# Top-k attention: where the masks are applied, and how the score rows are fed

**Profiler page.** One profiled execution on the slowest core, in us unless ns is written; L12 is line 12 of the kernel. 1 busy time (PEld: TensorE's weight loads), 2 busy tenths in 40 slices (PEclk: granted clock), 3 DMA queues, 4 the chain that ended last, 5 costly groups with the idle time before them and its releaser, 6 DMA issues.

```text
span 11703.6 us, 151199 instructions
## 1 busy us (share of the span) xinstructions
PE 8326.0 (71%) x39528; PEld 3039.3 (26%) x39528; DVE 7408.8 (63%) x12675; ACT 5440.6 (46%) x7132; POOL 3380.1 (29%) x1519
## 2 busy tenths in 40 slices
PE   9889984236988998424698899842369889984236
PEld 3222222133322222213332222221333222222133
DVE  5367756774537775677453777567745377757774
ACT  2335545762233554576223455457622345545762
POOL 4635440000463544000046354400004635440000
PEclk8989996567898999666789899965678889996667
DMA  0000000000000000000000000000000000000000
GB/s 21 11 12 1 1 1 0 0 1 0 15 11 12 1 1 1 0 0 1 0 15 12 11 1 1 1 1 0 1 3 12 13 10 1 1 1 1 0 1 8
DMA packets 20500, 54.21 MB, mean 5 GB/s; under 512 B 6304, under 2 KB 6304, under 8 KB 18592
## 3 DMA queue, kind: packets, MB, share of 16 engines
q1 hardware_dynamic: 10656, 33.14, 0.9%
q10 hardware_dynamic: 9216, 12.60, 0.5%
HBM read 12.16 MB, written 8.39 MB: 2 GB/s over the span
## 4 chain that ended last, share of the span: by engine, by line
PE 61%; DVE 14%; issue 13%; ACT 5%; POOL 3%; DVEq 2%; ACTq 2%; DMA 1%; POOLq 0%; SPq 0%; PEldq 0%
PE PS L322 17%; PE PS L343 9%; PE PS L351 6%; DVE SM L1027 5%; PE PS L592 4%; ACT ARENA L856 3%; PE PS L307 3%; PE PS L583 2%; POOL ARENA L967 2%; PE PS L308 2%; DVE ARENA L1289 2%; PE PS L314 1%; PE PS L315 1%; PE PS L403 1%; PE PS L690 1%
## 5 line engine op out<-in xcount | busy, mean ns | idle before, releaser
L1027 DVE TENSOR_REDUCE SM<-PS 128x1 f32<-128x512 f32 x5120 | 3397.8, 688 | 1564.6 <-PE PS L343 955.5
L715 ACT ACTIVATE ARENA<-PS 128x1024 f32<-128x1024 f32 x2560 | 2615.3, 1023 | 3242.6 <-PE PS L351 1946.1
L991 POOL TENSOR_TENSOR ARENA<-ARENA 128x1024 f32<-128x1024 f32 x896 | 2112.7, 2358 | 2379.1 <-ACT ARENA L715 1837.1
L343 PE MATMUL PS<-ARENA 96*128 96x512 f16 x4096 | 1607.7, 404 | 325.5 <-DVE SM L1027 250.1
L322 PE MATMUL PS<-ARENA 128*32 128x512 f32 (+1 forms) x10240 | 1662.4, 615 | 68.2 <-ACT ARENA L715 61.1
L573 PE MATMUL PS<-K,SM 128*1 128x1 f32 x32 | 3.0, 164 | 2011.2 <-DVE SM L1318 2011.2
L967 POOL TENSOR_TENSOR ARENA<-ARENA 128x1024 f32<-128x1024 f32 x480 | 1128.1, 2350 | 1044.4 <-ACT ARENA L715 1020.7
L1001 POOL COPY ARENA<-X 128x512 f32<-128x512 f32 x32 | 19.4, 613 | 4399.7 <-DVEq L269 4266.7
L351 PE MATMUL PS<-ARENA 98*128 (+1 forms) x4096 | 1242.8, 386 | 7.6 <-DVE ARENA L1042 3.5
L856 ACT ACTIVATE ARENA<-ARENA 128x1024 f16<-128x1024 f32 x864 | 979.3, 1135 | 258.6 <-DVE ARENA L1269 181.4
L343 PEld LDWEIGHTS PS<-ARENA 96*128 (+1 forms) x4096 | 376.1, 97 | 2163.5 <-issue 1786.4
(11 more groups left out here) (258 smaller groups left out, 9897.0 us busy)
## 6 DMA issues: line engine op xcount, KB each, us to landing
ARENA<-XIN SPq DMA_DIRECT2D x192, 64.0 KB, 2.1
ARENA<-XIN ACTq DMA_DIRECT2D x192, 64.0 KB, 2.1
XIN<-x_dram SPq DMA_DIRECT2D x4, 2048.0 KB, 12.9
out_dram<-X SPq DMA_DIRECT2D x4, 2048.0 KB, 8.1
W<-weights_dram SPq DMA_DIRECT2D x1, 2211.5 KB, 8.1
K<-consts_dram SPq DMA_DIRECT2D x1, 1472.0 KB, 11.2
```

Of the source, the lines that this page charges most:

```text
L343: return mm(PS[:, t % 2, :], QS[h][0:96, bass.ds(col + r * BLK, BLK)], KS[h][0:96, chunk(m)], start=True, stop=True)
L715: go(P[s % 4].rearrange("p (i n) -> p i n", i=2), PS[:, 2 + 2 * (s % 2):4 + 2 * (s % 2), :], ACT.Exp, scale=scale).then_inc(L.p_ready, 1)
L991: nc.gpsimd.tensor_tensor(PSUMS[j % 3], P[2 * j % 4], P[(2 * j + 1) % 4], ALU.add).then_inc(L1.p_summed, 1)
L1027: v.tensor_reduce(MX[:, t // 8, t % 8:t % 8 + 1], PS[:, t % 2, :], AX.X, ALU.max).then_inc(L.tile_free, 1)
```

**Timings so far.**

| What | Value |
|---|---|
| Median of three runs | 11,723.59 us |
| Lowest, highest | 11,721.57, 11,728.18 us |
| The profiled execution's own time | 11,705.15 us |
| Its span in the profile | 11,703.6 us |
| PE busy | 8,326.0 us (71%) |
| VectorE (DVE) busy | 7,408.8 us (63%) |
| ScalarE (ACT) busy | 5,440.6 us (46%) |
| GpSimd (POOL) busy | 3,380.1 us (29%) |
| Granted TensorE clock, mean of the span | 0.827 of full speed |

**Task.**

```python
q = _l2norm(q)
k = _l2norm(k)
attn = jnp.einsum('bhnd,bhmd->bhnm', q, k) * scale
k_num = max(int(N * K_RATIO), 1)          # 512 of 1024
_, idx = jax.lax.top_k(attn, k_num)
mask = jnp.zeros(flat_attn.shape, dtype=bool).at[rows, idx.reshape(-1, k_num)].set(True)
attn = jnp.where(mask.reshape(attn.shape), attn, jnp.float32(-1000000000.0))
attn = jax.nn.softmax(attn, axis=-1)
out = jnp.einsum('bhnm,bhmd->bhnd', attn, v)
```

**Modification.** The fourth phase is taken apart. A pair's thresholds become two more rows (96 and 97) of the query operand, against rows of ones of the key operand. A second set of score matmuls, now with keys on the partitions, then gives score minus threshold. ScalarE takes the exponential of it, and VectorE multiplies it by (score minus threshold >= 0). No transpose is left. This is issued for pair r-1 inside the six counting rounds of pair r, three tiles a round (`EXPS`); the last pair has it alone. ScalarE counts ten tiles and VectorE six in most of these rounds. The sum of a row's probabilities comes from a column of ones among the values, and a matmul with `zsel` spreads it over the rows ahead of the division. The values are summed in two halves (even and odd key blocks), which `take_rows` and `add_halves` add.

The search has one set of 16 sign passes in place of two. It counts against the midpoint of the fourth and fifth of the eight scores below the pivot (`FOUR`), group by group (`FOURS`). The cut is taken midway between the two scores on either side of it (the kernel works with their sum, twice the cut). The score rows use four pairs of PSUM banks in place of two. The next pair's heads are split into parts inside this search, in buffers of their own. The barriers between the phases are gone.

```diff
-        QS2 = [area(64 + 2 * i, 2, FP16) for i in range(2)]
-        PT2 = area(116, 8).rearrange("p (s n) -> p s n", s=2)
+        QS2 = [[area(64 + 4 * n + 2 * i, 2, FP16) for i in range(2)] for n in range(2)]
+        P2 = [area(108 + 4 * i, 4) for i in range(4)]
...
+        def by_dve(r, e):
+            return 6 if r >= 1 and e >= 1 else 7
+        FOURS = (0, 4, 8, 12, 15, 16)
+        EXPS = [range(3 * e, min(3 * e + 3, 16)) for e in range(6)]
...
@@ TensorE, score rows @@
-                            last = mm(PS[:, 4 + 2 * (t % 2) + m, :], QS2[t // 8][0:96, t % 8 * BLK:(t % 8 + 1) * BLK],
+                            last = mm(PS[:, (4 + 2 * t) % 8 + m, :], QS2[r % 2][t // 8][0:96, t % 8 * BLK:(t % 8 + 1) * BLK],
...
@@ TensorE, masks @@
-                                last = nc.tensor.transpose(PS[:, 2 * (t % 2) + j // 4, (j % 4) * BLK:(j % 4 + 1) * BLK],
-                                                           SROW[:, t, j * BLK:(j + 1) * BLK], k("ident"))
+                def rows_by_key(r):
+                    for d in range(18):
+                        if d < 16:
+                            i, j = d // 8, d % 8
+                            if d == 0:
+                                pe.wait_ge(cut_placed, b * 4 + (r + 1))
+                            if d >= 3:
+                                pe.wait_ge(p2_made, b * 64 + (16 * r + d - 2))
+                            for m in range(2):
+                                last = mm(PS[:, 2 + 2 * (d % 3) + m, :], KS2[r % 2][i][0:98, j * BLK:(j + 1) * BLK],
+                                          QS2[r % 2][i][0:98, chunk(m)], start=True, stop=True)
                             last.then_inc(x2_made, 1)
+                        if d % 2 == 1 and d >= 3:
+                            i, j = (d - 2) // 8, (d - 2) % 8
+                            pe.wait_ge(p2_made, b * 64 + (16 * r + d - 1))
+                            for n in range(2):
+                                for m in range(2):
+                                    at = 64 * n + 32 * m
+                                    last = mm(PS[at:at + 32, i, :], VT2[:, j - 1 + n, 2 * r + i, :],
+                                              P2[(d - 3 + n) % 4][:, chunk(m)], start=(j == 1), stop=(j == 7))
                             last.then_inc(pv2_done, 1)
...
@@ ScalarE, rounds of counting @@
+                    for e in range(EVALS - 1):
+                        if r < 4:
+                            act.wait_ge(mid_ready, b * (4 * EVALS) + (EVALS * r + e + 1))
+                            for t in range(by_dve(r, e), 16):
+                                signs(t, MID, -1.0)
+                        if r >= 1 and e == 0:
+                            place_cuts(r - 1)
+                        if r >= 1:
+                            for d in EXPS[e]:
+                                act.wait_ge(x2_made, b * 64 + (16 * (r - 1) + d + 1))
+                                if d >= 4:
+                                    act.wait_ge(pv2_done, b * 32 + (8 * (r - 1) + (d - 4) // 2 + 1))
+                                go(P2[d % 4].rearrange("p (m n) -> p m n", m=2), PS[:, 2 + 2 * (d % 3):4 + 2 * (d % 3), :],
+                                   ACT.Exp, scale=float(D2) ** -0.5).then_inc(e2_made, 1)
+                    if r >= 1:
+                        take_rows(r - 1)
+                    if r < 4:
+                        for g in range(len(FOURS) - 1):
+                            act.wait_ge(four_ready, b * 20 + (5 * r + g + 1))
+                            for t in range(FOURS[g], FOURS[g + 1]):
+                                signs(t, FOUR, -2.0)
+                            if r < 3 and g in (1, 2):
+                                split_heads(r + 1, range(4 * g - 4, 4 * g))
...
@@ VectorE @@
+                def cut_off(r, tiles):
+                    for d in tiles:
+                        dve.wait_ge(e2_made, b * 64 + (16 * r + d + 1))
+                        e = P2[d % 4].rearrange("p (m n) -> p m n", m=2)
+                        v.scalar_tensor_tensor(e, PS[:, 2 + 2 * (d % 3):4 + 2 * (d % 3), :], 0.0, e,
+                                               ALU.is_ge, ALU.mult).then_inc(p2_made, 1)
...
+                        for e in range(EVALS - 1):
+                            count(r, e)
+                            interpolate(e)
+                        if r >= 1:
+                            cut_off(r - 1, EXPS[EVALS - 2])
+                        largest_below(r)
+                        threshold(r)
+                    else:
+                        cut_off(3, range(16))
+                        add_halves(3)
...
@@ division @@
-                for g in range(2):
-                    v.reciprocal(RC2[:, g, :], Z2[:, g, :])
+                for j in range(4):
+                    dve.wait_ge(z2_spread, b * 4 + (j + 1))
+                    v.reciprocal(RC2[:, j // 2, chunk(j % 2)], PS[:, j, :])
```

More of the change, by code:

```diff
@@ L183, in SH @@
             return SM[:, 387 + 6 * g:390 + 6 * g]
-        THR = SM[:, 416:432]
         BAD, BADSUM, FLAG = SM[:, 432:448], SM[:, 448:449], SM[0:1, 449:450].bitcast(mybir.dt.int32)
[L186 to L192, removed]
+        RANK = SM[:, 496:505]
+        CUT = SM[:, 464:496].rearrange("p (t two) -> p t two", two=2)
+        (LOW, HIGH, DLOW, DHIGH, MID, CNT, DEV, POS, BELOW, OUTW, NEXT, SPAN, RDEV, FOUR, WHOLE, STEP) = (
+            ARENA[:, 128 * 256 + 16 * i:128 * 256 + 16 * i + 16] for i in range(16))
+        BEST = ARENA[:, 129 * 256:129 * 256 + 144].rearrange("p (t e) -> p t e", e=9)
+        NEAR = ARENA[:, 129 * 256 + 144:129 * 256 + 288].rearrange("p (t e) -> p t e", e=9)
+        CUT16 = SM[:, 416:424].bitcast(FP16)
+        JUNKF = JUNK[0]
         HP = ARENA[:, 0:66 * 66].rearrange("p (r c) -> p r c", c=66)
@@ L253, in build @@
         EVALS = 7
-        BY_DVE = 7
         AIM = 4.5
-        BY_ACT = 16 - BY_DVE
-        ACT_PASSES = (EVALS - 1) * BY_ACT + 16 + 16
+        NEAREST = 3.6
+        def by_dve(r, e):
+            return 6 if r >= 1 and e >= 1 else 7
+        ACT_PASSES = [sum(16 - by_dve(r, e) for e in range(EVALS - 1)) + 16 for r in range(4)]
+        DVE_PASSES = [sum(by_dve(r, e) for e in range(EVALS - 1)) for r in range(4)]
+        FOURS = (0, 4, 8, 12, 15, 16)
+        EXPS = [range(3 * e, min(3 * e + 3, 16)) for e in range(6)]
+        MARGIN = 2.0 ** -22
         SLOPE = 0.0625 * 2.5066 / N2
@@ L549, in _, with select @@
                 stage_end(pe, b, pe_at)
-                for pr in range(H2 // 2):
+                def select(r):
                     for j in range(8):
@@ L554, in _ @@
                         if j >= 4:
-                            pe.wait_ge(s2_free, b * (8 * 4) + (8 * pr + j - 3))
-                        mm(PS[0:96, j % 4, :], k("sel")[:, (2 * pr + i) * 96:(2 * pr + i + 1) * 96],
+                            pe.wait_ge(s2_free, b * (8 * 4) + (8 * r + j - 3))
+                        elif j == 0 and r == 1:
+                            pe.wait_ge(t2_free_act, b * (8 * 4) + 8)
+                            pe.wait_ge(t2_free_dve, b * (8 * 4) + 8)
+                        elif j == 0 and r >= 2:
+                            pe.wait_ge(p2_made, b * 64 + 16 * (r - 1))
@@ new lines, in cuts @@
+                def cuts(r):
+                    if r < 3:
+                        pe.wait_ge(t2_free_act, b * (8 * 4) + (8 * r + 16))
+                        pe.wait_ge(t2_free_dve, b * (8 * 4) + (8 * r + 16))
+                    else:
+                        pe.wait_ge(o2_taken, b * 4 + 3)
+                    pe.wait_ge(cut_split, b * 4 + (r + 1))
+                    for t in range(16):
+                        last = mm(PS[96:98, t // 4, (t % 4) * BLK:(t % 4 + 1) * BLK], CUT[:, t, :], k("ident"),
+                                  start=True, stop=True)
+                    last.then_inc(cut_rows, 1)
@@ new lines, in _ @@
+                select(0)
+                for r in range(5):
+                    if r < 4:
+                        rows_by_query(r)
+                    if r >= 1:
+                        cuts(r - 1)
+                        rows_by_key(r - 1)
+                    if r < 3:
+                        select(r + 1)
+                    if r < 4:
+                        if r == 3:
+                            pe.wait_ge(p2_made, b * 64 + 48)
+                        pe.wait_ge(bad_summed, b * 4 + (r + 1))
+                        mm(PS[0:1, 3, 0:1], BADSUM, k("mean")[:, 0:1], start=True, stop=True).then_inc(bad_total, 1)
@@ L831, in _, with split_heads @@
                 stage_end(act, b, act_at)
[L832 to L833 removed]
+                def split_heads(r, some=range(8)):
+                    for j in some:
                         i, z, t = j // 4, j // 2 % 2, j % 2
[L835 to L869, removed]
[L870 to L882 removed]
@@ new lines, in split_heads, with take_rows @@
+                        act.wait_ge(s2_made, b * (8 * 4) + (8 * r + j + 1))
```

(190 more changed lines are left out.)

189 lines of the change are left out of this document (52 added, 137 removed).

**Predicted.** Counting was taken as paced by ScalarE. Pairs of 153, 162, 162 and 155 us and last masks of 42 sum to 674, with the division 676 against 816: 560 us saved in all, 11,165 us, range 11,070 to 11,260.

**Effect.**

| What | Before | After |
|---|---|---|
| Median | 11,723.07 us (4 runs) | 12,341.96 us (4 runs) |
| Lowest, highest | 11,721.57, 11,728.18 us | 12,327.69, 12,352.85 us |
| Span of the profiled execution | 11,703.6 us | 12,326.2 us |
| Granted TensorE clock, mean | 0.827 | 0.798 |

What follows compares the result with a forecast made beforehand.

Steps and rivals of the forecast that it cites:

- the number of bisected pairs: In the top-k stage's search: the forecast time was added up with no pair sent into the bisection.
- the strongest way to the other side: New test of the ranks sends pairs into the bisection; two such pairs give about 12,230 us; chance of slower 0.02.
- The size of a bisection: In the top-k search: 26 rounds of 16 passes of about 1.28 us, 530 us a time.
- The price of everything else: Top-k stage with the division 676 us against 816: 140 us saved a batch, 560 in all.
- First pair: First pair of a batch in the top-k stage: about 153 us.
- Second, third: Second and third pair of a batch in the top-k stage: 162 us each.
- Its own masks, with nothing to hide in: Masks of a batch's fourth pair, with no next pair's counting to lie inside: about 42 us.
- Six rounds that host masks: Counting paced by ScalarE, with the previous pair's masks inside: about 92 us with placing the cuts, instead of 78.
- Search and threshold behind them: After counting: search about 50 us, where it took about 46, and 8 more for the longer threshold chain.
- Score rows: Score rows, fed by four pairs of banks, lose most of 7.1 us of idle time: about 12 us.
- Where the gain lies: The 53 us mask phase vanishes: transposes and copies dropped, exponentials and mask passes laid inside the next pair's counting.
- TensorE's clock: TensorE has so little to do in the top-k stage that a lower clock costs little; no figure given.

**Why the prediction was wrong.**

The forecast was 11,165 us with a range of 11,070 to 11,260 and a chance of 0.02 for slower. The measured time is 12,341.96 us, 619 us slower than before.

**The main cause.** The kernel runs a bisection of over 600 us for a pair in which a single row fails a test, and the new test of a whole count fails in two pairs of this data. Two of sixteen pairs were bisected, for 617.5 and 611.9 us, where none was before. With the whole-count test left out (such a row then gets a wrong cut), the kernel took 11,110.73 us, 1,231 us less, and the trace had no bisection. The test fails because ScalarE counts scores above and below the midpoint of the fourth and fifth score. When these two differ by the last bit of a 32-bit number, their sum, rounded, is exactly twice one of them. That score is then counted as neither above nor below, and half the sum of the signs is not whole. With the count taken against twice the fifth score itself, which needs no rounding, neither of these two pairs was bisected (another one was, for a reason not shown). A kernel that flagged just this case from the scores, without reading a count, bisected the same two pairs. The search before the change had no such trap: it rounded its first count, and its check of the threshold let a deviation of one through (only a square above 1.5 failed).

**The step that failed** is the number of bisected pairs. The forecast time was added up with none, and the chance of slower was 0.02. The prediction did name the bisection as the strongest way to the other side, "the new test of the ranks sends pairs into the bisection", with two such pairs and about 12,230 us. The runs showed exactly two. It had no row behind taking none: a trace of the kernel before can't show how often a new test fails, since that hangs on the data. The diff could raise the question. The new point is a rounded sum of two scores, and the count is then taken against these same two in each of 32,768 rows. The mean gap of 8.8e-05 between neighbouring scores looks wide, yet by the estimate from it (scores of size 0.034, last bit 3.7e-09) 1.4 rows have a gap of one last bit at any one rank.

**The size of a bisection** was put at 530 us, from 416 passes of 1.28 us. It was 617.5 and 611.9. Each pass stands behind a drain, and passes start 1.38 us apart (7,512.07 and 7,513.45), not 1.28; that gives 574 us. The few small steps and the branch at the end of each of the 26 rounds, 1.5 to 1.7 us, give the other 38 to 43. For two bisections 530 us each is 169 us too little, so even the named case, 12,230 us, lies below the measured time.

**The price of everything else** was close. A sum of 140 us saved per batch, 560 in all, was forecast. With the whole-count test left out, and so without bisections, 603.6 us were measured, inside the forecast range. In the stage the saving was 157 us a batch where 142 were forecast, and about 6 us a batch were lost outside it where 2 were; no run shows what these went to, so a part of the agreement is two errors that cancel. The parts of the first batch:

| Part | Forecast | Measured |
|---|---|---|
| First pair | 153 us | 152.4 |
| Second, third | 162 each | 159.5, 157.3 |
| Fourth | 155 | 154.0 |
| Its own masks, with nothing to hide in | 42 | 35.8 |
| Six rounds that host masks | 92 | 89.9 |
| Search and threshold behind them | 58 | 57.6 |
| Score rows | 12 | 10.4 to 12.2 |

The largest error is in the last masks. Their 16 tiles ran in 21.3 us, 1.33 a tile; the prediction gave no row for its 42.

**Where the gain lies** was told only in part. The forecast spoke of passes laid inside the next pair's counting. When all 16 mask tiles were put behind the last counting round instead, the kernel took 182 us more. So the overlap is worth 182 of 604 us. The larger part, 421 us, is there without it: masks that need no transposes and copies, one set of sign passes less and no barriers between the phases. How much each of these gives was not measured.

**TensorE's clock**, forecast to cost little, did not decide the outcome. It was granted at 0.62 in the stage of the first batch after the change and 0.64 before. During the bisections it was at 0.50 of full speed, the lower of the two levels, 1.2 GHz, with TensorE all but idle (1.62 us busy in 617.54), so there was no work for it to slow. It does show in the last masks of a batch. There ScalarE stood still for 5.9 us in all until TensorE's score tiles came, and a set of eight matmuls with the values took 1.93 us while the granted clock was 0.74 and 1.06 us once it was 1.00. No run fixes the clock, so its price over the stage stays open.

**What to carry to other kernels.**

A slow path that one row in 32,768 can open belongs in the sum as a price times a count, and the count comes from the data and the arithmetic, not from the trace of a kernel with another test. When a point is made from two values and then compared with those values, ask what happens if they are neighbours: a midpoint in the same precision may be one of them. Work put inside another engine's loop is worth only what the loop doesn't grow by; here 22 us of masks cost 6 us of longer rounds. What stays open is a remedy: no run here gives every row a right cut without a bisection.

**What the runs showed of the hardware.**

- A drain between two full-width VectorE passes cost 0.18 us here: passes of 1.28 us started 1.20 us apart when nothing stood between them but a semaphore long passed (1,982.58 and 1,983.78 us in the second pair's counting, below), and 1.38 us apart with a drain (7,512.07 and 7,513.45 us in the bisection). Over 832 passes that is 150 us.

```profile
1982.58 1.28 DVE L1292 TENSOR_SCALAR_CACHE_REDUCE ARENA<-ARENA 128x1024 f16<-128x1024 f32 x1 [0.19 <-issue]
...
1983.78 1.27 DVE L1292 TENSOR_SCALAR_CACHE_REDUCE ARENA<-ARENA 128x1024 f16<-128x1024 f32 x1
```

- ScalarE's sign pass gave zero for a score exactly equal to the point. With the point at twice the fifth score and half a count added, a count is whole only in that case, and 15 of 16 pairs, 2,048 rows each, passed the test for a whole count in every row.
- The 32-bit sum on VectorE and the comparison inside ScalarE's sign pass seem to agree to the last bit: the test of a sum found equal to twice a score on VectorE, and the test of a sign count that isn't whole on ScalarE, named the same two of sixteen pairs.
